# VectorE's order inside a Householder step, from the root to the dot products

## The chip, the core and the metric

The kernel runs on one core of one Trainium2 chip. The metric is the device time of one launch in microseconds, median of several runs.

## What is computed

A graph network of four layers works on x (16 x 512 x 128) and an adjacency matrix (512 x 512), with a residual sum and a layer norm after each. The third layer needs all eigenvectors of the normalized Laplacian:

```
deg = jnp.sum(A, axis=0) + jnp.sum(A, axis=1) - jnp.diagonal(A)
L_norm = d_inv_sqrt[:, None] * (jnp.diag(deg) - A) * d_inv_sqrt[None, :]
_, U = jnp.linalg.eigh(L_norm)
agg = jnp.einsum('mn,bnd->bmd', U.T, features)
h = jax.nn.relu(agg @ W1 + b1)
return jnp.einsum('nm,bmd->bnd', U, h @ W2 + b2)
```

The kernel finds them in three stages: it brings the 512 x 512 matrix to tridiagonal form with Householder reflections, finds the eigenvalues and eigenvectors of that form, and applies the reflections backwards. The change lies in the first stage. Beside it the kernel computes pieces of the first layer, whose graph convolution does not depend on the eigenvectors.

## The kernel before

Function `tridiagonal` makes 510 Householder steps, one after another, in 16 panels of 32 (the last has 30). In a panel the matrix itself stays as it was at the panel's start; each step corrects what it reads by the pairs (v, w) of the panel's earlier steps, and the matrix is updated at the panel's end. The 512 columns stand as C = 4 groups of 128 on the 128 partitions. A step works on the n groups that are left: n is 4 in panels 0 to 3, 3 in panels 4 to 7, 2 in panels 8 to 11 and 1 in panels 12 to 15. Below, j is the step's number in its panel; what VectorE multiplies and sums over earlier pairs grows with j and n.

A step passes through four engines, each with its own instruction queue, in program order:

- ScalarE takes the root of the column's squared norm (L828). VectorE then works through a row of small operations: q = 1/root (L414), the sign (L415), q2 (L417), half_alpha (L419), nb (L427, written into `off_panel`), h (L429, written into `tau_panel`), prod (L403 into `prod_x`, the products with earlier pairs), v (L433), ae_new (L403 into `ae_terms`), tau = 1/h (L437), inv_nb = 1/nb (L439), corr (L442), ae (L444), v_corr_ae (L450), v_y (L453), y_base (L455) and pp (L457; with n = 1 it is L461), the partial dot products. prod has to wait for the coefficients of the earlier pairs, which TensorE makes (L683).
- TensorE sums pp over the partitions (L735; with n = 1 it is L738, with v as its weights). VectorE meanwhile does y (L464), prod_e (L403), y_scaled (L474), ae_old (L480, out to `ae_terms`) and y_kept (L483), and then makes the next column x (L488) from TensorE's sum, from y_kept and from GpSimd's x_scaled (L577, then L578), which needs inv_nb and tau.
- ScalarE waits for tau, scales v by it (L833), halves that (L836) and then copies the next column of the matrix into `prod_e` (L839). ae_old reads this copy.
- After x come xx and its sum (L494, L497), TensorE's sum of the norm (L672, L675 with n below 3), and the root of the next step.

Steps are tied by semaphores. `mark` counts each VectorE operation in `dve_did`, and `after("name")` lets VectorE wait until the named operation of its own has ended, since an operation may start before the one ahead of it has finished.

From panel 3 on each step also hosts one piece of the graph convolution: TensorE runs it between the step's matrix products and its dot product (L631 to L657), and ScalarE moves a finished piece out after the root.

Of the kernel before, what the change touches and what calls it, by code (L numbers as in the profile page):

```python
# [8 lines left out]
ALU = mybir.AluOpType  # L9
ACT = mybir.ActivationFunctionType  # L10
AX = mybir.AxisListType
ds = bass.ds

P = 128
# [193 lines left out]

NB = 32
DELTA = 2.0 ** -50  # L210
HOSTS = range(3, 16)
WEIGHT_LOADS = 23
HALF = (slice(0, N // 2), slice(N // 2, N))

# [1 line left out]
def tridiagonal(nc, k):  # L216
# [11 lines left out]
    with ExitStack() as ctx:  # L228
# [80 lines left out]
        size_ready = sem("size_ready")  # L309
        largest_ready = sem("largest_ready")  # L310
        block = ctx.enter_context(nc.Block())
        q, q2, sgn, inv_nb, tau, k2, half_alpha = (sc[:, i:i + 1] for i in range(7))
        v1, v2 = totals[:, 0:1], totals[:, 1:2]
        panels = [(p, p * NB, min(NB, HOUSE - p * NB), p * NB // P) for p in range(N // NB)]
        pos = {}

        def window(c, start, steps):
            return vwv[:, c].rearrange("p j t -> p (j t)")[:, 8 + start:8 + start + 4 * steps]

        def norm_of(n):  # L320

# [3 lines left out]
        def _(dve):  # L325
            did = [0]

            def mark(ins, *name):

                did[0] += 1  # L330
                ins.then_inc(dve_did, 1)
                pos[name] = did[0]

            def after(*name):
                dve.wait_ge(dve_did, pos[name])
# [53 lines left out]
            def step(j, row, c0, last):  # L389
# [11 lines left out]
                def scaled(out, first_pair, count, by):  # L401

                    return dve.tensor_tensor(out.rearrange("p c (j t) -> p c j t", t=2),  # L403
                                             vwv[:, c0:C, 2 + first_pair:2 + first_pair + count, 0:2],
                                             by.rearrange("p (j t) -> p j t", t=2).unsqueeze(1).broadcast_to([P, n, count, 2]),
                                             ALU.mult)
# [8 lines left out]
                mark(dve.tensor_scalar(sgn, alpha, 0.0, 0.5, ALU.is_ge, ALU.subtract), "sgn")  # L415
                after("q")
                mark(dve.scalar_tensor_tensor(out=q2, in0=q, scalar=s, in1=root[:], op0=ALU.mult, op1=ALU.add), "q2")  # L417
                after("sgn")
                mark(dve.tensor_tensor(half_alpha, sgn, alpha, ALU.mult), "half_alpha")  # L419
                if j == 0:  # L420
                    dve.wait_ge(panel_kept, row // NB)
                    dve.wait_ge(column_ready, row + 1)
# [2 lines left out]
                    pair_terms()  # L425
                after("q2")
                mark(dve.tensor_tensor(nb, q2, sgn, ALU.mult), "nb")  # L427
                after("half_alpha")
                mark(dve.scalar_tensor_tensor(out=h, in0=q2, scalar=half_alpha, in1=s, op0=ALU.mult, op1=ALU.add), "h")  # L429
                if j and n > 2:  # L430
                    pair_terms()
                after("nb")
                mark(dve.scalar_tensor_tensor(out=v[:, c0:C], in0=e, scalar=nb, in1=x, op0=ALU.mult, op1=ALU.add), "v")  # L433
                if j:
                    mark(scaled(ae_terms[:, c0:C, 1:1 + 2 * new], j - new, new, coef[:, 2 * j:2 * j + 2 * new]), "ae_new")
                after("h")
                mark(dve.reciprocal(tau, h), "tau", row)  # L437
                dve.wait_ge(e_ready, row + 1)
                mark(dve.reciprocal(inv_nb, nb), "inv_nb", row)  # L439
                if j:  # L440
                    after("prod")
                    mark(dve.tensor_reduce(corr, prod[:, c0:C, 0:2 * j], AX.X, ALU.add), "corr")  # L442
                    after("ae_new")
                    mark(dve.tensor_reduce(ae, ae_terms[:, c0:C, 0:1 + 2 * new], AX.X, ALU.add), "ae", row)  # L444
                else:
                    mark(dve.memset(corr, 0.0), "corr")
                after("corr")
                if n > 1:
                    after("ae", row)
                    mark(dve.tensor_tensor(v_y_ae[:, :, c0:C, PARTS], corr_ae[:, :, c0:C],  # L450
                                           v[:, c0:C].unsqueeze(1).broadcast_to([P, 2, n]), ALU.mult), "v_corr_ae")
                    dve.wait_ge(product_ready, row + 1)
                    mark(dve.tensor_tensor(v_y_ae[:, 0, c0:C, 0:PARTS], product[:, c0:C, :],  # L453
                                           v[:, c0:C].unsqueeze(2).broadcast_to([P, n, PARTS]), ALU.mult), "v_y")
                    mark(dve.tensor_reduce(y[:, c0:C], product[:, c0:C, :], AX.X, ALU.add), "y_base")  # L455
                    after("v_y")
                    mark(dve.tensor_reduce(pp_sum[:], v_y_ae[:, :, c0:C, :].rearrange("p t c i -> p t (c i)"), AX.X, ALU.add),  # L457
                         "pp", row)
                else:
                    dve.wait_ge(product_ready, row + 1)  # L460
                    mark(dve.tensor_tensor(corr, product[:, c0, 0:1], corr, ALU.add), "pp", row)  # L461
                if n > 1:
                    after("y_base")
# [128 lines left out]
        def _(pe):  # L592
# [107 lines left out]
            for p, base, steps, c0 in panels:  # L700
                n = C - c0
                for j in range(steps):
                    row = base + j
                    x_slot = j % 2
                    if row:
                        pe.wait_ge(e_ready, row)
                        pe.wait_ge(vt_ready, row)
                    if 2 <= j < steps - 1:
                        if j > 2:
                            pe.wait_ge(dve_did, pos["prod_e", row])  # L710
                        row_of(row + 1, j - 1)
                    if j:
                        pe.wait_ge(dve_did, pos["x" if n <= 2 else "xx", row])
                    norm(j, c0)
                    if j == 0:
                        pe.wait_ge(dve_did, pos["split", p] if n > 1 else pos["changed", p, C - 1])
                    if n > 1:
                        if row:
                            pe.wait_ge(parts_ready, row)
                        middle = c0 + (1 if n > 2 else 0)  # L720
                        if n > 2:
                            products(c0, range(c0, middle))
                        if j:
                            coefs(row, j)
                        products(c0, range(middle, C)).then_inc(product_ready, 1)
                    else:
                        if j:
                            coefs(row, j)
                        pe.matmul(product[:, c0, 0:1], A[:, c0, c0 * P:N], vwv[:, c0, x_slot, 1:2],
                                  start=True, stop=True).then_inc(product_ready, 1)  # L730
                    if p in HOSTS:
                        next(beside, None)
                    if n > 1:
                        pe.wait_ge(dve_did, pos["pp", row])
                        pe.matmul(totals[:, 0:2], k.ones[:], pp_sum[:], start=True, stop=True).then_inc(dot_ready, 1)  # L735
                    else:
                        pe.wait_ge(dve_did, pos["pp", row])
                        pe.matmul(totals[:, 0:2], v[:, c0:C].broadcast_to([P, P]), corr_ae[:, :, c0], start=True, stop=True)\  # L738
                            .then_inc(dot_ready, 1)
# [20 lines left out]
        def _(act):  # L760
# [57 lines left out]
            for p, base, steps, c0 in panels:  # L818
                n = C - c0
                casts(p, c0, None)  # L820
                for j in range(steps):
# [5 lines left out]
                    act.wait_ge(norm_ready, row + 1)  # L827
                    act.activation(root[:], norm_of(n)[:, 0:1], ACT.Sqrt, bias=tiny[:]).then_inc(root_ready, 1)  # L828
                    act.copy(vwv[:, c0:C, 1 - j % 2, 2], first[:, c0:C, row + 1]).then_inc(e_ready, 1)
                    if p in HOSTS:  # L830
                        next(beside, None)
                    act.wait_ge(dve_did, pos["tau", row])
                    act.activation(vwv[:, c0:C, 2 + j, 0:3:2], v[:, c0:C].unsqueeze(2).broadcast_to([P, n, 2]), ACT.Copy,  # L833
# [1496 lines left out]
```

## Time and profile before

| | |
|---|---|
| median of 3 runs | 4095.76 us (4094.0 to 4096.33) |
| the profiled execution | 4098.32 us, its span in the trace 4096.6 us |
| busy in the span | PE 83%, DVE 79%, ACT 36%, POOL 24% |
| Householder steps | 510, first VectorE operation at 56.2 us, last step's at 2338.1 us |

The profiler lists each instruction with start and length. PE is TensorE's matmul, PEld its weight load, DVE is VectorE, ACT ScalarE, POOL GpSimd. The Householder steps take more than half of the span, and the engines' busy shares say little about them, as every step is one chain through several engines.

### The profile page before, as it was taken

To read this page: it belongs to the slowest core of one execution; us is meant where nothing else is said; L and a number is where in the kernel's file an instruction comes from. 1 tells how busy PE (TensorE), PEld (TensorE's weight loads), DVE (VectorE), ACT (ScalarE), POOL (GpSimd) and SP (SyncE) were. 2 spreads that over 40 slices of the span, in tenths; PEclk is the share of its full clock that TensorE was granted. 3 is DMA by queue.
4 is the path that set the end of the run, shared out by engine and by line. 5 is a ranking of instruction groups with operands and counts; after the bars stand their busy time and mean duration, and the time that the engine had idled before them with its cause. 6 is when DMAs were issued, how large, how long until landed. Compare 5 with 4: busy or idle time off the path is not lost. (4 is left out here: it accounts for less than half of the span.)

```text
span 4096.6 us, 70753 instructions
## 1 busy us (share of the span) xinstructions
PE 3383.5 (83%) x18245; PEld 2331.9 (57%) x18245; DVE 3255.4 (79%) x19948; ACT 1474.9 (36%) x5505; POOL 989.2 (24%) x3537
## 2 busy tenths in 40 slices
PE   3666678888888988899999879899868999779975
PEld 3555665666666776677777633443334666545633
DVE  6988988888888877777777799998899999723375
ACT  1232333333333333333333266454565111343305
POOL 2322322323333333332222255334600000000000
PEclk9955555555555555555555599899988999879967
DMA  3000000000000000000000000000000000000001
GB/s 84 2 2 2 2 2 2 1 1 2 1 1 1 1 1 1 1 1 1 1 1 1 1 1 1 1 1 1 1 1 1 1 1 1 1 0 1 1 0 42
DMA packets 14162, 17.19 MB, mean 4 GB/s; under 512 B 407, under 2 KB 10046, under 8 KB 13758
## 3 DMA queue, kind: packets, MB, share of 16 engines
q1 hardware_dynamic: 13758, 12.67, 1.1%
q8 instruction: 148, 2.42, 0.3%
q14 instruction: 256, 2.10, 0.2%
HBM read 8.47 MB, written 4.19 MB: 3 GB/s over the span
## 5 line engine op out<-in xcount | busy, mean ns | idle before, releaser
L577 POOL TENSOR_SCALAR x_scaled<-vwv,sc 128x4 f32<-128x4 f32 (+3 forms) x510 | 177.6, 348 | 1107.6 <-DVE corr_ae L442 535.4
L735 PEld LDWEIGHTS totals<-pp_sum,ones 128*128 128x128 f32 x768 | 191.7, 310 | 355.7 <-DVE pp_sum L457 352.8
L1434 DVE SCALAR_TENSOR_TENSOR lanes<-lanes,rows,piv 128x60 f32<-128x60 f32 x1536 | 362.5, 283 | 6.2 <-DVE piv L1456 0.5
L833 ACT ACTIVATE vwv<-v,sc 128x8 f32<-128x8 f32 (+3 forms) x510 | 152.4, 299 | 584.5 <-DVE sc L437 584.5
L735 PE MATMUL totals<-pp_sum,ones 128*128 128x2 f32 x768 | 224.7, 362 | 166.0 <-DVE pp_sum L457 162.0
L1442 DVE SCALAR_TENSOR_TENSOR piv<-piv,off,lanes 128x60 f32<-128x60 f32 x1536 | 359.0, 271 | 0.0
L683 PE MATMUL on_all<-x_on_pairs_sum,ones 128*128 128x4 f32 (+30 forms) x988 | 306.6, 404 | 50.8 <-ACT x_on_pairs_sum L846 24.0
L694 PEld LDWEIGHTS product<-x_parts,A_parts 128*128 128x128 f16 x7424 | 327.3, 115 | 37.2 <-DVE A_parts L385 23.7
L1088 PE MATMUL gate_ps<-h_sb,u 128*128 128x512 f32 (+1 forms) x504 | 315.5, 733 | 23.3 <-ACT gate L1258 23.2
L694 PE MATMUL product<-x_parts,A_parts 128*128 128x3 bf16 x7424 | 302.0, 168 | 24.2 <-DVE A_parts L385 22.7
L683 PEld LDWEIGHTS on_all<-x_on_pairs_sum,ones 128*128 128x128 f32 x988 | 247.5, 311 | 75.0 <-ACT x_on_pairs_sum L846 35.6
L687 PE MATMUL on_all<-vwv,first 128*128 128x2 f32 (+28 forms) x924 | 282.5, 396 | 0.0
L672 PE MATMUL totals<-xx_sum,ones 128*128 128x2 f32 x512 | 147.9, 358 | 130.4 <-DVE xx_sum L497 87.7
L842 ACT CAST x_parts<-vwv 128x4 bf16<-128x4 f32 (+2 forms) x384 | 77.4, 202 | 486.1 <-DVE vwv L488 486.1
L687 PEld LDWEIGHTS on_all<-vwv,first 128*128 128x128 f32 x924 | 251.9, 332 | 0.0
L846 ACT ACTIVATE x_on_pairs_sum<-vwv,first 128x4 f32<-128x4 f32 (+1 forms) x494 | 147.1, 298 | 280.4 <-DVE vwv L500 280.4
L672 PEld LDWEIGHTS totals<-xx_sum,ones 128*128 128x128 f32 x512 | 128.0, 308 | 165.9 <-DVE xx_sum L497 118.3
L675 PE MATMUL change<-vwv 128*128 128x2 f32 x764 | 201.9, 357 | 9.1 <-DVE sc L491 8.5
L675 PEld LDWEIGHTS change<-vwv 128*128 128x128 f32 x764 | 182.8, 319 | 29.1 <-issue 10.0
L488 DVE SCALAR_TENSOR_TENSOR vwv<-x_scaled,totals,y_scaled 128x4 f32<-128x4 f32 (+3 forms) x510 | 116.2, 228 | 99.8 <-PE totals L735 45.0
L414 DVE RECIPROCAL sc<-root 128x1 f32<-128x1 f32 x510 | 83.1, 163 | 133.7 <-ACT root L828 128.3
L1258 ACT ACTIVATE gate<-gate_ps,gate_bias 128x512 f32<-128x512 f32 (+1 forms) x252 | 152.6, 634 | 92.9 <-PE gate_ps L1093 79.7
(531 smaller groups left out, 8776.5 us busy)
## 6 DMA issues: line engine op xcount, KB each, us to landing
out_dram<-x_sb SPq DMA_DIRECT2D x4, 1024.0 KB, 7.0
adj_sb<-adj_dram SPq DMA_DIRECT2D x1, 1024.0 KB, 5.9
alpha<-L_gnn_alpha_train_dram SPq DMA_DIRECT2D x1, 256.0 KB
w<-L_gnn_Wg_dram SPq DMA_DIRECT2D x2, 64.0 KB
w<-L_gnn_W_dram SPq DMA_DIRECT2D x2, 64.0 KB
edge_row<-L_gnn_src_dram SPq DMA_DIRECT2D x1, 128.0 KB
edge_row<-L_gnn_dst_dram SPq DMA_DIRECT2D x1, 128.0 KB
x_sb<-x_dram SPq DMA_DIRECT2D x4, 0.5 KB, 10.5
```

The lines of the kernel that those rows point to most:

```text
L577: link(pool.tensor_scalar(x_scaled[:, c0:C], x, tau, inv_nb, ALU.mult, ALU.mult))
L672: pe.matmul(norm_of(n), k.ones[:], xx_sum[:], start=True, stop=True).then_inc(norm_ready, 1)
L675: last = pe.matmul(norm_of(n), vwv[:, c, j % 2, 1:2].broadcast_to([P, P]), vwv[:, c, j % 2, 1:3], start=(c == c0), stop=(c == C - 1))
L683: pe.matmul(coef[:, 0:used], k.ones[:], on_pairs_sum[:, 0:used], start=True, stop=True).then_inc(coef_ready, 1)
L687: pe.matmul(row_e[:, 0:2 * count].rearrange("p (j t) -> p j t", t=2), first[:, c, row:row + 1].broadcast_to([P, P]), vwv[:, c, 2:2 + count ...
L694: last = pe.matmul(product[:, r, 0:PARTS], parts[:, i, c, r * P:(r + 1) * P], x_parts[:, c, :], start=(c == c0 and i == 0), stop=(c == C - ...
L735: pe.matmul(totals[:, 0:2], k.ones[:], pp_sum[:], start=True, stop=True).then_inc(dot_ready, 1)
L833: act.activation(vwv[:, c0:C, 2 + j, 0:3:2], v[:, c0:C].unsqueeze(2).broadcast_to([P, n, 2]), ACT.Copy, scale=tau).then_inc(vt_ready, 1)
L1088: last = pe.matmul(here.rearrange("p (b w) -> p b w", w=u.nw), wih_t[:, w + g, :], windows(u), start=True, stop=(u.t == 0))
L1258: act.activation(gate[:, u.slot, g, 0:u.size], gate_bank(u, p), FUNCS[g], bias=k.gate_bias[:, w + g:w + g + 1]).then_inc(free, 1)
L1434: pair(dve.scalar_tensor_tensor(out=term[:, way, :], in0=flat, scalar=rows[:, way, row:row + 1], in1=poly[:, b, way, s + 1, :], op0=ALU.su ...
L1442: pair(dve.scalar_tensor_tensor(out=poly[:, b, way, s + 2, :], in0=poly[:, b, way, s, :], scalar=off2[:, way, row:row + 1], in1=term[:, wa ...
```

## The change

Between q2 and pp VectorE's operations stand in a new order, and one is gone. half_alpha is no longer made; h is now nb times alpha plus s instead of q2 times half_alpha plus s, so it needs nb, and it stands behind v and ae_new. tau, which needs h, and inv_nb move behind. v_y now comes ahead of v_corr_ae, and pp waits for v_corr_ae where it waited for v_y. The choice of the steps that host a piece of the convolution is written as a function, and gives the same steps as before (`p >= 3`, since `j >= 0` always holds).

```
-HOSTS = range(3, 16)
+HOSTS_FROM, HOST_STEP = 3, 0
...
+        def hosts(p, j, n):
+
+            return p >= HOSTS_FROM and (n < C or j >= HOST_STEP)
...
-                after("sgn")
-                mark(dve.tensor_tensor(half_alpha, sgn, alpha, ALU.mult), "half_alpha")
...
                 mark(dve.tensor_tensor(nb, q2, sgn, ALU.mult), "nb")
-                after("half_alpha")
-                mark(dve.scalar_tensor_tensor(out=h, in0=q2, scalar=half_alpha, in1=s, op0=ALU.mult, op1=ALU.add), "h")
                 if j and n > 2:
                     pair_terms()
                 after("nb")
                 mark(dve.scalar_tensor_tensor(out=v[:, c0:C], in0=e, scalar=nb, in1=x, op0=ALU.mult, op1=ALU.add), "v")
                 if j:
                     mark(scaled(ae_terms[:, c0:C, 1:1 + 2 * new], j - new, new, coef[:, 2 * j:2 * j + 2 * new]), "ae_new")
+                mark(dve.scalar_tensor_tensor(out=h, in0=nb, scalar=alpha, in1=s, op0=ALU.mult, op1=ALU.add), "h")
+                if j:
+                    after("ae_new")
+                    mark(dve.tensor_reduce(ae, ae_terms[:, c0:C, 0:1 + 2 * new], AX.X, ALU.add), "ae", row)
+                    after("prod")
+                    mark(dve.tensor_reduce(corr, prod[:, c0:C, 0:2 * j], AX.X, ALU.add), "corr")
+                else:
+                    mark(dve.memset(corr, 0.0), "corr")
                 after("h")
                 mark(dve.reciprocal(tau, h), "tau", row)
-                dve.wait_ge(e_ready, row + 1)
-                mark(dve.reciprocal(inv_nb, nb), "inv_nb", row)
-                if j:
-                    after("prod")
-                    mark(dve.tensor_reduce(corr, prod[:, c0:C, 0:2 * j], AX.X, ALU.add), "corr")
-                    after("ae_new")
-                    mark(dve.tensor_reduce(ae, ae_terms[:, c0:C, 0:1 + 2 * new], AX.X, ALU.add), "ae", row)
-                else:
-                    mark(dve.memset(corr, 0.0), "corr")
-                after("corr")
+                dve.wait_ge(product_ready, row + 1)
                 if n > 1:
-                    after("ae", row)
+                    mark(dve.tensor_tensor(v_y_ae[:, 0, c0:C, 0:PARTS], product[:, c0:C, :],
+                                           v[:, c0:C].unsqueeze(2).broadcast_to([P, n, PARTS]), ALU.mult), "v_y")
+                    after("corr")
                     mark(dve.tensor_tensor(v_y_ae[:, :, c0:C, PARTS], corr_ae[:, :, c0:C],
                                            v[:, c0:C].unsqueeze(1).broadcast_to([P, 2, n]), ALU.mult), "v_corr_ae")
-                    dve.wait_ge(product_ready, row + 1)
-                    mark(dve.tensor_tensor(v_y_ae[:, 0, c0:C, 0:PARTS], product[:, c0:C, :],
-                                           v[:, c0:C].unsqueeze(2).broadcast_to([P, n, PARTS]), ALU.mult), "v_y")
+                    dve.wait_ge(e_ready, row + 1)
+                    mark(dve.reciprocal(inv_nb, nb), "inv_nb", row)
                     mark(dve.tensor_reduce(y[:, c0:C], product[:, c0:C, :], AX.X, ALU.add), "y_base")
-                    after("v_y")
+                    after("v_corr_ae")
                     mark(dve.tensor_reduce(pp_sum[:], v_y_ae[:, :, c0:C, :].rearrange("p t c i -> p t (c i)"), AX.X, ALU.add),
                          "pp", row)
                 else:
-                    dve.wait_ge(product_ready, row + 1)
+                    dve.wait_ge(e_ready, row + 1)
+                    mark(dve.reciprocal(inv_nb, nb), "inv_nb", row)
+                    after("corr")
                     mark(dve.tensor_tensor(corr, product[:, c0, 0:1], corr, ALU.add), "pp", row)
```

VectorE's queue in a step with n = 3 (panel 4, j = 5), from h to pp, before. `off_panel` holds nb, `tau_panel` h, `sc` the small scalars, and a wait for `tri_dve_did` is one for VectorE's own earlier operation:

```order
L429 SCALAR_TENSOR_TENSOR tau_panel<-sc,totals 128x1 [waits tri_dve_did]
L403 TENSOR_TENSOR prod_x<-vwv,on_all 128x3x10 [waits coef_ready]
L433 SCALAR_TENSOR_TENSOR v<-vwv,off_panel 128x3 [waits tri_dve_did]
L403 TENSOR_TENSOR ae_terms<-vwv,on_all 128x3x4
L437 RECIPROCAL sc<-tau_panel 128x1 [waits tri_dve_did]
L439 RECIPROCAL sc<-off_panel 128x1 [waits e_ready]
L442 TENSOR_REDUCE corr_ae<-prod_x 128x3 [waits tri_dve_did]
L444 TENSOR_REDUCE corr_ae<-ae_terms 128x3 [waits tri_dve_did]
L450 TENSOR_TENSOR v_y_ae<-corr_ae,v 128x2x3 [waits tri_dve_did]
L453 TENSOR_TENSOR v_y_ae<-product,v 128x3x3 [waits product_ready]
L455 TENSOR_REDUCE y<-product 128x3
L457 TENSOR_REDUCE pp_sum<-v_y_ae 128x2 [waits tri_dve_did]
```

The same place in the changed kernel:

```order
L407 TENSOR_TENSOR prod_x<-vwv,on_all 128x3x10 [waits coef_ready]
L433 SCALAR_TENSOR_TENSOR v<-vwv,off_panel 128x3 [waits tri_dve_did]
L407 TENSOR_TENSOR ae_terms<-vwv,on_all 128x3x4
L436 SCALAR_TENSOR_TENSOR tau_panel<-off_panel,totals 128x1
L439 TENSOR_REDUCE corr_ae<-ae_terms 128x3 [waits tri_dve_did]
L441 TENSOR_REDUCE corr_ae<-prod_x 128x3 [waits tri_dve_did]
L445 RECIPROCAL sc<-tau_panel 128x1 [waits tri_dve_did]
L448 TENSOR_TENSOR v_y_ae<-product,v 128x3x3 [waits product_ready]
L451 TENSOR_TENSOR v_y_ae<-corr_ae,v 128x2x3 [waits tri_dve_did]
L454 RECIPROCAL sc<-off_panel 128x1 [waits e_ready]
L455 TENSOR_REDUCE y<-product 128x3
L457 TENSOR_REDUCE pp_sum<-v_y_ae 128x2 [waits tri_dve_did]
```

h went from ahead of prod to behind ae_new; tau and inv_nb went behind both sums, and inv_nb is now the third operation ahead of pp.

VectorE's queue in a step with n = 1 (panel 12, j = 9), from v to ae_old, before:

```order
L433 SCALAR_TENSOR_TENSOR v<-vwv,off_panel 128x1 [waits tri_dve_did]
L403 TENSOR_TENSOR ae_terms<-vwv,on_all 128x4
L437 RECIPROCAL sc<-tau_panel 128x1 [waits tri_dve_did]
L439 RECIPROCAL sc<-off_panel 128x1 [waits e_ready]
L442 TENSOR_REDUCE corr_ae<-prod_x 128x1 [waits tri_dve_did]
L444 TENSOR_REDUCE corr_ae<-ae_terms 128x1 [waits tri_dve_did]
L461 TENSOR_TENSOR corr_ae<-product,corr_ae 128x1 [waits product_ready,tri_dve_did]
L403 TENSOR_TENSOR prod_e<-vwv,on_all 128x16 [waits row_ready2]
L474 SCALAR_TENSOR_TENSOR y_scaled<-corr_ae,sc,below 128x1 [waits tri_dve_did]
L480 TENSOR_REDUCE ae_terms<-prod_e 128x1 [waits tri_dve_did,column_ready]
```

The same place in the changed kernel:

```order
L433 SCALAR_TENSOR_TENSOR v<-vwv,off_panel 128x1 [waits tri_dve_did]
L407 TENSOR_TENSOR ae_terms<-vwv,on_all 128x4
L436 SCALAR_TENSOR_TENSOR tau_panel<-off_panel,change 128x1
L439 TENSOR_REDUCE corr_ae<-ae_terms 128x1 [waits tri_dve_did]
L441 TENSOR_REDUCE corr_ae<-prod_x 128x1 [waits tri_dve_did]
L445 RECIPROCAL sc<-tau_panel 128x1 [waits tri_dve_did]
L461 RECIPROCAL sc<-off_panel 128x1 [waits e_ready,product_ready]
L463 TENSOR_TENSOR corr_ae<-product,corr_ae 128x1 [waits tri_dve_did]
L407 TENSOR_TENSOR prod_e<-vwv,on_all 128x16 [waits row_ready2]
L476 SCALAR_TENSOR_TENSOR y_scaled<-corr_ae,sc,below 128x1 [waits tri_dve_did]
```

tau stood right behind ae_new and now stands behind h and both sums; the number of operations from v to pp went from 7 to 8, as h came in.

## Rows read from the trace of the kernel before

**Rows 1.** Costliest groups, L735: busy, mean ns of one, idle before and its releaser

```profile
L735 PEld LDWEIGHTS totals<-pp_sum,ones 128*128 128x128 f32 x768 | 191.7, 310 | 355.7 <-DVE pp_sum L457 352.8
```

**Rows 2.** VectorE, timeline, n = 3, panel 5, j = 4: start us, length us

```profile
868.59 0.16 DVE L414 RECIPROCAL sc<-root 128x1 f32<-128x1 f32 x1 [0.40 <-ACT root L828]
...
868.79 0.22 DVE L417 SCALAR_TENSOR_TENSOR sc<-sc,totals,root 128x1 f32<-128x1 f32 x1
...
869.04 0.16 DVE L427 TENSOR_TENSOR off_panel<-sc 128x1 f32<-128x1 f32 x1
869.12 0.21 DVE L429 SCALAR_TENSOR_TENSOR tau_panel<-sc,totals 128x1 f32<-128x1 f32 x1
869.25 0.17 DVE L403 TENSOR_TENSOR prod_x<-vwv,on_all 128x24 f32<-128x24 f32 x1
869.33 0.22 DVE L433 SCALAR_TENSOR_TENSOR v<-vwv,off_panel 128x3 f32<-128x3 f32 x1
...
869.75 0.16 DVE L444 TENSOR_REDUCE corr_ae<-ae_terms 128x3 f32<-128x15 f32 x1
870.01 0.21 DVE L450 TENSOR_TENSOR v_y_ae<-corr_ae,v 128x6 f32<-128x6 f32 x1
870.14 0.15 DVE L453 TENSOR_TENSOR v_y_ae<-product,v 128x9 f32<-128x9 f32 x1
...
870.33 0.18 DVE L457 TENSOR_REDUCE pp_sum<-v_y_ae 128x2 f32<-128x24 f32 x1
...
871.28 0.23 DVE L488 SCALAR_TENSOR_TENSOR vwv<-x_scaled,totals,y_scaled 128x3 f32<-128x3 f32 x1 [0.25 <-PE totals L735]
```

**Rows 3.** VectorE, timeline, n = 4, panel 1, j = 20

```profile
309.77 0.21 DVE L429 SCALAR_TENSOR_TENSOR tau_panel<-sc,totals 128x1 f32<-128x1 f32 x1
310.04 0.32 DVE L403 TENSOR_TENSOR prod_x<-vwv,on_all 128x160 f32<-128x160 f32 x1
...
311.11 0.17 DVE L450 TENSOR_TENSOR v_y_ae<-corr_ae,v 128x8 f32<-128x8 f32 x1
...
312.21 0.15 DVE L483 SCALAR_TENSOR_TENSOR y_scaled<-vwv,y_scaled 128x4 f32<-128x4 f32 x1
312.40 0.23 DVE L488 SCALAR_TENSOR_TENSOR vwv<-x_scaled,totals,y_scaled 128x4 f32<-128x4 f32 x1
```

**Rows 4.** TensorE, timeline, the same step: the coefficients

```profile
309.38 0.63 PE L683 MATMUL on_all<-x_on_pairs_sum,ones 128*128 128x44 f32 x2
```

**Rows 5.** All engines, timeline, n = 2, panel 9, j = 6

```profile
1471.37 0.14 DVE L439 RECIPROCAL sc<-off_panel 128x1 f32<-128x1 f32 x1
...
1471.61 0.35 POOL L577 TENSOR_SCALAR x_scaled<-vwv,sc 128x2 f32<-128x2 f32 x1 [1.66 <-DVE corr_ae L442]
1471.76 0.21 DVE L450 TENSOR_TENSOR v_y_ae<-corr_ae,v 128x4 f32<-128x4 f32 x1
...
1472.04 0.20 POOL L578 TENSOR_TENSOR x_scaled<-x_scaled,below 128x2 f32<-128x2 f32 x1
...
1473.02 0.23 DVE L488 SCALAR_TENSOR_TENSOR vwv<-x_scaled,totals,y_scaled 128x2 f32<-128x2 f32 x1 [0.26 <-PE totals L735]
```

**Rows 6.** All engines, timeline, n = 1, panel 15, j = 10

```profile
2268.16 0.16 DVE L437 RECIPROCAL sc<-tau_panel 128x1 f32<-128x1 f32 x1
...
2268.79 0.17 ACT L839 COPY prod_e<-A 128x1 f32<-128x1 f32 x1
...
2269.00 0.17 DVE L480 TENSOR_REDUCE ae_terms<-prod_e 128x1 f32<-128x19 f32 x1
...
2269.09 0.16 DVE L483 SCALAR_TENSOR_TENSOR y_scaled<-vwv,y_scaled 128x1 f32<-128x1 f32 x1
...
2269.44 0.22 DVE L488 SCALAR_TENSOR_TENSOR vwv<-x_scaled,totals,y_scaled 128x1 f32<-128x1 f32 x1 [0.19 <-PE totals L738]
```

**Rows 7.** VectorE's pp and TensorE's dot product, timeline, n = 1, panel 13, j = 10

```profile
2032.70 0.16 DVE L461 TENSOR_TENSOR corr_ae<-product,corr_ae 128x1 f32<-128x1 f32 x1
...
2033.53 0.59 PE L738 MATMUL totals<-corr_ae,v 128*128 128x2 f32 x2
```

More of the change, by code:

```diff
@@ L311, in tridiagonal @@
         block = ctx.enter_context(nc.Block())
-        q, q2, sgn, inv_nb, tau, k2, half_alpha = (sc[:, i:i + 1] for i in range(7))
+        q, q2, sgn, inv_nb, tau, k2 = (sc[:, i:i + 1] for i in range(6))
         v1, v2 = totals[:, 0:1], totals[:, 1:2]
@@ L730, in _ @@
                                   start=True, stop=True).then_inc(product_ready, 1)
-                    if p in HOSTS:
+                    if hosts(p, j, n):
                         next(beside, None)
@@ L829, in _ @@
                     act.copy(vwv[:, c0:C, 1 - j % 2, 2], first[:, c0:C, row + 1]).then_inc(e_ready, 1)
-                    if p in HOSTS:
+                    if hosts(p, j, n):
                         next(beside, None)
```

## The prediction

> **What bounds the kernel now.** I read the page's costliest groups first. TensorE's dot product waits for VectorE's pp: its weight load stood idle for 355.7 us, of which 352.8 us ended with pp [rows 1]. So in these steps the path runs through VectorE from the root to pp, then through TensorE back to x, and everything behind x (norm, root) hangs on x. Next I read the timeline of single steps at each width n. In the step with n = 3, counted from the root's reciprocal at 868.59, v starts at 0.74, pp at 1.74 and x at 2.69 us; VectorE idles 0.25 us just before x, for TensorE [rows 2]. Whatever moves x moves the step's end by as much, as nothing behind x changes.
>
> Three rules for VectorE's queue can be read from these rows. **A**: an operation that waits for nothing new starts 0.08 us before the end of the one ahead (h 869.12 + 0.21 - 0.08 = 869.25, where prod starts). **B**: one that waits for a VectorE result starts 0.03 to 0.04 us after that result's end (q2 ends at 869.01, nb starts at 869.04). **C**: v_corr_ae, which has two waits in the code, starts 0.10 us after ae's end (869.91 to 870.01) [rows 2]. The extra 0.07 is what a second wait costs.
>
> **The change, part by part, n of 2 and more.**
>
> *half_alpha goes.* For n of 3 and 4 this is worth nothing by itself: nb waits for q2's end anyway (rule B), and half_alpha lay in that gap [rows 2].
>
> *h leaves the place before prod.* h holds the queue for 0.13 us (rule A). Now prod can start 0.08 after nb's start, at 0.53 instead of 0.66, and v at nb's end plus 0.04, that is 0.65 instead of 0.74: 0.09 us won. This holds only where the coefficients are there. In the step with n = 4 and j = 20 the queue was free for prod at 309.90, but prod started at 310.04 [rows 3], right behind the coefficients, which ended at 310.01 [rows 4]. There prod, and v with it, stay where they are, and this part gives nothing. With n = 2, prod stands ahead of nb, and both half_alpha's place and h's are saved before v only as far as nb's result lets it: 0.04 us where the coefficients are early.
>
> *From v to pp.* Before, two stalls stood here. v_corr_ae started 0.26 after ae began, where rule A would give 0.08: 0.18 lost. pp waited for v_y, 0.03 to 0.04 beyond rule A [rows 2]. In the new order h comes in (0.13 more), ae waits for ae_new, which by then has just ended (0.00 to 0.02), v_corr_ae has one wait for corr, two operations back, and pp has inv_nb and y_base between itself and its input. So both stalls go, and the queue alone sets pp: -0.18 - 0.04 + 0.13 = -0.09; with ns-exact lengths -0.10 to -0.11. For the new h, both scalar and addend lie in PSUM; I take its length as unchanged.
>
> *What x gets of it.* The step with n = 3, j = 4: -0.09 - 0.11 = -0.20. With n = 4, j = 20, VectorE's own queue rather than TensorE ends the wait: y_kept ends at 312.36 and x starts at 312.40 [rows 3]; all of that queue moves up with pp, less one spacing (y_scaled no longer waits quite as little behind prod_e), so x gains 0.09.
>
> *inv_nb and tau come later.* inv_nb was over at 1471.51 in the step with n = 2; GpSimd started x_scaled 0.10 later, its two operations were over at 1472.24, and x came at 1473.02: 0.78 us of room [rows 5]. Now inv_nb starts 0.46 later and x 0.15 earlier, which leaves 0.17. The shortest time from x_scaled's end to x that I find anywhere is 0.09, so it stays hidden, by 0.08 to 0.2 us. tau starts 0.2 to 0.4 later. ScalarE's three operations behind it have the room with n of 2 and more, by 0.03 to 0.1 us ahead of ae_old, which itself has more.
>
> **n = 1.** No such room here. prod is held by the coefficients in every step, so v moves by 0.01 at most. From v to pp there was no stall (pp waited for corr alone), so h only adds, and pp comes 0.07 later. And ae_old is held by the column copy: copy's end 2268.96, ae_old 2269.00; the copy follows tau through ScalarE's queue, 0.63 after tau's start [rows 6]. tau stood 0.20 behind v, now 0.48 (ae_new 0.13, h 0.07, ae 0.13, corr 0.07, tau 0.08): 0.27 later net. So ae_old starts at 2269.27, y_kept ends at 2269.52, x starts at 2269.56 instead of 2269.44: **0.12 lost**, growing with j as ae_old's sum does. Only in some 27 of 115 steps is it free: those that host one of two late pieces, where TensorE's dot product starts at 2033.53, long after pp's end at 2032.86, so that x comes late anyway [rows 7].
>
> **The sum.** I replayed all steps with rules A to C on each operation's own start and length. Replaying the old order gives the measured x within 0.01 us at every width. The new order gives, as a mean over j = 1 to 30, for x:
>
> - n = 4: -0.134 us (-0.21 for j below 8, -0.09 for j from 16), 124 steps: -16.6
> - n = 3: -0.139 (-0.17 and -0.10), 124 steps: -17.2
> - n = 2: -0.125 (-0.14 and -0.11), 124 steps: -15.5
> - n = 1: +0.084 (+0.04 and +0.12), 122 steps: +10.2
> - j = 0, without sums over pairs, but with h behind v: +0.04, 16 steps: +0.6
>
> Sum -38.5 us. The profiled execution took 4098.3 us, so 4059.8; the median of the runs lies 2.6 us below the profiled execution, so **4057 us**.
>
> **A rule weighed.** The rows show that an extra wait costs: v_corr_ae comes 0.10 behind its input, nb 0.03 [rows 2]. The Trainium skill, VectorE: DVE Perf Modes, § Rules for kernel authors, advises to minimize the number of chained operations and not the semaphores, and § The DRAIN you can't avoid reports the same total with and without semaphores. By that rule this change saves half_alpha alone and the rest of the order is worth nothing; the first rival below is that case. Another page, Perfetto Trace Analysis, § Identifying Dependency Chains, says that an instruction with several waits may have extra semaphore instructions inserted ahead of it; the 0.10 agrees.
>
> **The rivals.**
>
> *Only the operation that goes counts* (6%). If starts are spaced by the engine alone and the stall before v_corr_ae is its own, the gain is one place in the queue, 0.07 us, on the 372 steps with n of 2 and more: -26; with n = 1 at +10: 4082. Against it: half_alpha lay under q2, and L450 alone shows the wider gap.
>
> *n = 1 loses nothing* (10%). If ScalarE has the copy ready as before, pp's +0.07 is partly under a hosted piece: +1 instead of +10, so 4048. Against it: the copy's end and ae_old's start are 0.04 apart [rows 6].
>
> *GpSimd in VectorE's way* (14%). v_corr_ae took 0.21 while GpSimd's x_scaled ran [rows 5], and 0.17 where it did not [rows 3]. GpSimd's four operations now start some 0.45 later, so the last lies beside x, k2 or xx, which are on the path. At 0.04 each for one or two of them, on 372 steps: +15 to +30, less some 5 that v_corr_ae wins, so 4067 to 4082. The Trainium skill, Advanced Engine Details and Errata, § GPSIMD Details, says that the two engines share an SBUF interface and conflict where a VectorE operation has two SBUF inputs.
>
> *ScalarE's branch sets every width: slower* (4%). tau, and all that ScalarE does behind it, is 0.3 to 0.4 later. If ae_old and y_kept came 0.15 us later than in my replay in every step, the replay gives +1 us, that is no gain; at 0.25 it gives +44 us, 4140. It decides from about 0.16 on. For it speaks n = 1, where this is already the bound; against it, 0.03 to 0.1 us of room at L480 and 0.1 more at x with n of 2 and 3.
>
> *x_scaled too late* (4%): the same through GpSimd. With 0.15 more than I count the gain falls to 28 us (4067), with 0.2 to 9 us.
>
> **How the numbers follow.** My forecast, 4052 to 4064, has 60%; about 2% are left for what I don't see. The range takes in the cheap end of n = 1 and the dear end of GpSimd: **4044 to 4082**. A measurement here tells 0.2%, 8 us, from nothing. Faster by more: the forecast, the first three rivals and most of the last, 92%; same 4%, slower 4%.
>
> **What would show it.** In the profile after: with n = 3, j = 4, v at 0.65, pp at 1.53 and x at 2.49 after the root's reciprocal; no gap beyond rule A between corr and pp; with n = 4, j = 20, prod still behind L683 and x only 0.09 earlier; with n = 1, ae_old right behind the column copy, x at 2.43 in place of 2.30 in the step of [rows 6], and the span from panel 12 on about 10 us longer, while panels 0 to 11 are 49 us shorter. I am wrong if v_corr_ae still shows a gap, if x with n of 2 and more waits for x_scaled or the column copy, or if x, k2 or xx have grown.

## The result and the profile after

The changed kernel takes 4058.1 us (median of 4 runs, 4056.47 to 4059.08) beside 4094.9 for the kernel before on the same chip: ratio 0.991, 95% interval 0.9892 to 0.9927. The forecast was 4057 us, range 4044 to 4082.

The profiled execution has a span of 4057.3 us. Summed from root's reciprocal to root's reciprocal in both traces (after minus before, by width):

| | n = 4 | n = 3 | n = 2 | n = 1 | sum |
|---|---|---|---|---|---|
| forecast, us | -16.6 | -17.2 | -15.5 | +10.2 | -38.5 with j = 0 |
| traces, us | -15.0 | -17.9 | -17.3 | +11.7 | -38.5 |

First the page's group for the dot product, which answers to [rows 1]: busy, mean ns, idle before.

```profile
L737 PEld LDWEIGHTS totals<-pp_sum,ones 128*128 128x128 f32 x768 | 192.4, 311 | 295.1 <-DVE pp_sum L457 289.9
```

TensorE waits 289.9 us for pp where it waited 352.8. Next VectorE's timeline in the step of [rows 2], n = 3, panel 5, j = 4 (start, length):

```profile
847.07 0.17 DVE L418 RECIPROCAL sc<-root 128x1 f32<-128x1 f32 x1 [0.40 <-ACT root L830]
...
847.61 0.17 DVE L407 TENSOR_TENSOR prod_x<-vwv,on_all 128x24 f32<-128x24 f32 x1
847.72 0.22 DVE L433 SCALAR_TENSOR_TENSOR v<-vwv,off_panel 128x3 f32<-128x3 f32 x1
...
848.14 0.17 DVE L441 TENSOR_REDUCE corr_ae<-prod_x 128x3 f32<-128x24 f32 x1
...
848.36 0.16 DVE L451 TENSOR_TENSOR v_y_ae<-corr_ae,v 128x6 f32<-128x6 f32 x1
...
848.57 0.17 DVE L457 TENSOR_REDUCE pp_sum<-v_y_ae 128x2 f32<-128x24 f32 x1
...
849.51 0.25 DVE L490 SCALAR_TENSOR_TENSOR vwv<-x_scaled,totals,y_scaled 128x3 f32<-128x3 f32 x1 [0.18 <-PE totals L737]
```

Counted from 847.07, v starts at 0.65, pp at 1.50, x at 2.44 us (before 0.74, 1.74, 2.69). From corr to pp each start follows the last by 0.06 to 0.09: no stall is left. v_corr_ae is also shorter, 0.16 for 0.21; GpSimd's x_scaled, which ran beside it before, now starts later, with y.

The step of [rows 3], n = 4, panel 1, j = 20:

```profile
299.38 0.16 DVE L418 RECIPROCAL sc<-root 128x1 f32<-128x1 f32 x1
...
300.18 0.32 DVE L407 TENSOR_TENSOR prod_x<-vwv,on_all 128x160 f32<-128x160 f32 x1 [0.18 <-PE on_all L685]
...
302.29 0.15 DVE L485 SCALAR_TENSOR_TENSOR y_scaled<-vwv,y_scaled 128x4 f32<-128x4 f32 x1
...
302.48 0.23 DVE L490 SCALAR_TENSOR_TENSOR vwv<-x_scaled,totals,y_scaled 128x4 f32<-128x4 f32 x1
```

prod still waits for the coefficients, and x follows the end of y_kept (302.44) by 0.04: the bounds are the forecast's. x stands at 3.10 after the reciprocal, before it stood at 3.16. The step of [rows 6], n = 1, panel 15, j = 10, all engines:

```profile
2225.16 0.16 DVE L418 RECIPROCAL sc<-root 128x1 f32<-128x1 f32 x1 [0.31 <-ACT root L830]
...
2226.45 0.15 DVE L445 RECIPROCAL sc<-tau_panel 128x1 f32<-128x1 f32 x1
...
2227.07 0.18 ACT L841 COPY prod_e<-A 128x1 f32<-128x1 f32 x1
...
2227.28 0.17 DVE L482 TENSOR_REDUCE ae_terms<-prod_e 128x1 f32<-128x19 f32 x1 [0.31 <-ACT prod_e L841]
2227.37 0.17 DVE L485 SCALAR_TENSOR_TENSOR y_scaled<-vwv,y_scaled 128x1 f32<-128x1 f32 x1
...
2227.57 0.23 DVE L490 SCALAR_TENSOR_TENSOR vwv<-x_scaled,totals,y_scaled 128x1 f32<-128x1 f32 x1
```

tau is followed 0.62 later by the column copy, ae_old stood idle 0.31 us for it, and y_kept and x follow at once: x at 2.41 after the reciprocal, 2.30 before. Over the whole trace, ae_old's line says what ended VectorE's idle time before it (us, times):

```profile
  ACT prod_e L841: 35.2, 116
```

Before, the copy ended 0.3 us, once.

### The profile page after: what moved, and what is told of

Same layout as the page of the kernel before. It is cut to its first block and busy times, and to the rows that moved or that the text cites. A ratio compares the mean times of both kernels' runs of the same rounds, so it can differ in the third digit from the quotient of the medians.

```text
span 4057.3 us, 69859 instructions
## 1 busy us (share of the span) xinstructions
PE 3390.9 (84%) x18245; PEld 2329.1 (57%) x18245; DVE 3226.7 (80%) x19438; ACT 1483.1 (37%) x5505; POOL 982.0 (24%) x3537
## 5 line engine op out<-in xcount | busy, mean ns | idle before, releaser
L579 POOL TENSOR_SCALAR x_scaled<-vwv,sc 128x4 f32<-128x4 f32 (+3 forms) x510 | 177.5, 348 | 1302.4 <-DVE y L455 858.2
L737 PEld LDWEIGHTS totals<-pp_sum,ones 128*128 128x128 f32 x768 | 192.4, 311 | 295.1 <-DVE pp_sum L457 289.9
L677 PE MATMUL change<-vwv 128*128 128x2 f32 x764 | 201.7, 357 | 11.2 <-DVE sc L493 8.2
L1564 DVE SCALAR_TENSOR_TENSOR piv<-rec,neg,piv 128x4 f32<-128x4 f32 x1022 | 179.0, 217 | 0.0
```

The costliest lines, as they stand in the source:

```text
L579: link(pool.tensor_scalar(x_scaled[:, c0:C], x, tau, inv_nb, ALU.mult, ALU.mult))
L677: last = pe.matmul(norm_of(n), vwv[:, c, j % 2, 1:2].broadcast_to([P, P]), vwv[:, c, j % 2, 1:3], start=(c == c0), stop=(c == C - 1))
L1564: pair(dve.scalar_tensor_tensor(out=piv[:, row + 1, way, :], in0=rec[:, way, :], scalar=sq[:, row + 1, way:way + 1], in1=piv[:, row + 1, w ...
```

## The experiments

Each ratio is taken against runs of the kernel before from the same session. For h alone, one wait less, half_alpha back and the old order at n = 1 these have a median of 4096.4 us, for the others 4095.8. Sums by width are made as above, against the trace of before.

**h alone.** The kernel before, with only half_alpha dropped and h moved:

```
-                mark(dve.tensor_tensor(half_alpha, sgn, alpha, ALU.mult), "half_alpha")
-                mark(dve.scalar_tensor_tensor(out=h, in0=q2, scalar=half_alpha, in1=s, ...), "h")
...
                     mark(scaled(ae_terms[:, c0:C, 1:1 + 2 * new], ...), "ae_new")
+                mark(dve.scalar_tensor_tensor(out=h, in0=nb, scalar=alpha, in1=s, ...), "h")
                 after("h")
                 mark(dve.reciprocal(tau, h), "tau", row)
```

> The kernel before with one part of the change alone: half_alpha gone, h made from nb and placed directly behind ae_new, with tau, inv_nb, corr, ae in their old order behind it. Theory (VectorE's in-order queue with rules A to C, replayed on the trace of before): v comes 0.09 us earlier with n of 3 and 4 where the coefficients are early, but tau then stands directly behind h and blocks the queue until h's result is there, 0.25 us instead of 0.08, and this stall is paid in every step: x moves by +0.21 us at n = 4, +0.18 at n = 3, +0.22 at n = 2, +0.16 at n = 1, so +94 us, 4189 us. Rival (the gain is that of one operation fewer, wherever h stands): -26 to 0 us, 4069 to 4095 us.

4208.6 us, ratio 1.0274 (1.026 to 1.0288), +30.2, +32.1, +30.0 and +21.4 us by width. The same step as [rows 2] there:

```profile
905.88 0.17 DVE L414 RECIPROCAL sc<-root 128x1 f32<-128x1 f32 x1 [0.40 <-ACT root L825]
...
906.53 0.22 DVE L429 SCALAR_TENSOR_TENSOR v<-vwv,off_panel 128x3 f32<-128x3 f32 x1
...
906.75 0.21 DVE L432 SCALAR_TENSOR_TENSOR tau_panel<-off_panel,totals 128x1 f32<-128x1 f32 x1
906.99 0.16 DVE L434 RECIPROCAL sc<-tau_panel 128x1 f32<-128x1 f32 x1
...
907.79 0.18 DVE L454 TENSOR_REDUCE pp_sum<-v_y_ae 128x2 f32<-128x24 f32 x1
```

v comes at 0.65 as in the changed kernel, but tau waits out h (906.96 to 906.99), and pp stands at 1.91 instead of 1.74. So one part of the change, without the reorder that gives h's result time to arrive, costs 112 us; the reorder is what pays. At n = 3 the sum holds an item that nothing in my account had; the next runs show it.

**One wait less.** The kernel before, v_corr_ae waiting for ae alone:

```
-                after("corr")
                 if n > 1:
-                    after("ae", row)
+                    after("ae", row) if j else after("corr")
...
                 else:
+                    after("corr")
```

At j = 0 corr is the later one, and v_corr_ae waits for that; n = 1 keeps its wait for corr.

> The kernel before with v_corr_ae waiting once, for ae alone, where it waited for corr and then for ae (ae is the later of the two, so nothing is left out). No operation moves. Theory: the second wait costs 0.066 us of the path at every n of 2 and more; v_corr_ae then starts 0.04 us behind ae's end instead of 0.10; x -0.066 at n = 4, -0.058 at n = 3, -0.064 at n = 2, 0 at n = 1: -23 us, 4072 us. Rival (a semaphore wait costs nothing beside the engine's own spacing; the gap before v_corr_ae is its own): 0 us, 4095 us, and the gap stays 0.10.

4081.3 us, ratio 0.9965 (0.9951 to 0.9978): -7.0, +1.2, -9.7 and 0.0 us. So a second wait does cost, 0.06 to 0.08 us a step at n = 4 and 2. At n = 3 the dot product starts 0.07 us earlier too, and in three steps of four so does x; what takes the gain away sits in the fourth, as the next run shows.

**half_alpha back.** The changed kernel with the old half_alpha computed in its old place, read by nobody:

```
                 mark(dve.scalar_tensor_tensor(out=q2, ...), "q2")
+                after("sgn")
+                mark(dve.tensor_tensor(half_alpha, sgn, alpha, ALU.mult), "half_alpha")
```

> The changed kernel with half_alpha made again in its old place, behind q2, and used by nobody. Theory: it lies under q2's result, which nb waits for, so nothing at n of 3 and 4; at n = 2 it stands ahead of prod and costs 0.01 us where the coefficients are early; +2 us on the changed kernel, 4060 us. Rival (only the operation that goes counts): the gain goes back with it, +26 us, 4084 us.

4067.3 us, ratio 0.9927 (0.9915 to 0.994). Against the changed kernel +0.8, +8.7, +0.7 and +0.2 us: nothing at three widths, as expected, and 9 us at n = 3, which neither theory has. The timeline at n = 3, panel 4, j = 6 and then j = 7, VectorE (y_kept and x of each, then k2):

```profile
713.26 0.15 DVE L487 SCALAR_TENSOR_TENSOR y_scaled<-vwv,y_scaled 128x3 f32<-128x3 f32 x1
713.61 0.23 DVE L492 SCALAR_TENSOR_TENSOR vwv<-x_scaled,totals,y_scaled 128x3 f32<-128x3 f32 x1 [0.20 <-PE totals L739]
...
717.37 0.15 DVE L487 SCALAR_TENSOR_TENSOR y_scaled<-vwv,y_scaled 128x3 f32<-128x3 f32 x1
718.34 0.23 DVE L492 SCALAR_TENSOR_TENSOR vwv<-x_scaled,totals,y_scaled 128x3 f32<-128x3 f32 x1 [0.82 <-PE totals L739]
718.48 0.21 DVE L495 SCALAR_TENSOR_TENSOR sc<-off_panel,totals 128x1 f32<-128x1 f32 x1
```

In j = 6 x follows the start of the dot product by 0.72. In j = 7 the dot product started at 717.26, so x was due at 717.98, and came at 718.34. At n = 3 x is late by the same 0.35 us in j = 3, 7, 11 ... 27 of all four panels, 28 steps in all, in this run and in both above, and in no other step. What is common: with VectorE's records numbered from 0 through the whole trace, semaphore waits included, x in j = 7 is number 4415, and each late one is 63 modulo 128. A step at n = 3 has 32 records in these three kernels, 33 in the kernel before and 31 in the changed one, so only in the three does that number fall on the same operation again and again.

Not every record with this number is late. Where an operation has more than one semaphore to wait for, a wait can stand in VectorE's queue as a record of its own; x has one right ahead of it in every step (DVEq is VectorE's queue):

```profile
L491 DVEq EVENT_SEMAPHORE  x510: 49/50/2406, 57.9 to 2311.7; - x170
```

In the ten traces of this case, n of 2 and more, I took the operations right behind such a wait that normally follow it within 0.1 us. All 145 that are number 63 modulo 128 start over 0.3 us late (median 0.35), and none of the 10223 others does. Two to six places behind such a wait the delay shrinks, to nothing in many cases, and from the seventh place on number 63 is never late by more than 0.04 us. So the delay belongs to a place in the stream, and it shows only close behind a wait that stands alone.

**Seven ahead.** half_alpha back, and seven memsets of one scalar once, ahead of panel 4; and the same in the run with one wait less:

```
+                if p == 4:
+                    for i in range(7):
+                        if i:
+                            after("filler")
+                        mark(dve.memset(k2, 0.0), "filler")
```

> The changed kernel with the unused half_alpha back in its old place (4067.3 us), plus seven one-element memsets once, on VectorE ahead of panel 4. The trace of that kernel shows x 0.35 us late in every fourth step at n = 3 alone: in steps j = 3, 7, 11 ... 27, with nothing on any engine that it waits for, and x is then each time VectorE's record number 63, counted modulo 128 over the whole program; a step at n = 3 has 32 records there, so that the 128th always falls on the same instruction. Theory (every 128th instruction of VectorE comes 0.35 us late, and what it costs hangs on which instruction it is): with seven records more ahead of it the late one at n = 3 is prod_e, 17th in the step, for which nobody waits; x is late in none of these steps, n = 3 gives back 28 times 0.33 = 9 us, and the time is 4058.5 us. Rival (the delay belongs to x, to the longer step or to the graph convolution's pieces, not to a place in VectorE's stream): 4067 to 4068 us, x late in every fourth step as before.

> The kernel before with v_corr_ae waiting for ae alone (4081.3 us; my estimate for it had been 4072), plus the same seven memsets ahead of panel 4. Its steps at n = 3 have 32 records on VectorE as well. Theory (the 128th instruction): x is late in none of the 28 steps of n = 3 where it was, the lost 9.7 us come back, and the time is 4071.5 us, which is what a wait of 0.07 us less in each step of n >= 2 gives. Rival (at n = 3 the second wait was hidden anyway): 4081 us, no change from the seven memsets.

4062.9 us (4058.6 to 4065.7; ratio 0.9919, 0.9905 to 0.9932) and 4070.1 us (ratio 0.9938, 0.9926 to 0.9951). At n = 3 the traces give 8.5 and 10.1 us back. The step j = 7 of panel 4 with half_alpha and the seven (pp, y, the dot product, x):

```profile
719.50 0.17 DVE L459 TENSOR_REDUCE pp_sum<-v_y_ae 128x2 f32<-128x24 f32 x1
719.63 0.19 DVE L468 TENSOR_TENSOR y<-y,corr_ae 128x3 f32<-128x3 f32 x1
...
720.03 0.50 PEld L744 LDWEIGHTS totals<-pp_sum,ones 128*128 128x128 f32 x2 [0.23 <-DVE prod_e L407]
...
720.75 0.23 DVE L492 SCALAR_TENSOR_TENSOR vwv<-x_scaled,totals,y_scaled 128x3 f32<-128x3 f32 x1 [0.47 <-PE totals L744]
```

x follows the dot product by 0.72 again. Number 63 modulo 128 is now y, not prod_e as I had expected, and it is not late either: it starts 0.12 after pp, as in the steps around, since no wait stands alone near ahead of it. So the seven do not move a delay to where nobody waits, they move the number to a place where the delay does not show. That a place in the stream decides is shown in both kernels: seven cheap instructions, ahead of panel 4 and up to 127 steps away from x, take its delay away.

For the second kernel the median fell by 11.2 us, where 9.7 were expected. For the first it fell by 4.4 us and not by 9. Its trace enters the first step 1.4 us later, is 1.7 us longer at n = 4, ahead of the memsets, and 3.9 us longer behind the last step. That last part, in which no edit changes anything, takes 1754.7 to 1760.0 us in the ten traces; I take the missing 4 us for such a spread between executions, which is not shown.

The page's DMA queues show what may feed it. One of two instruction queues, in the kernel before (packets, MB):

```profile
q14 instruction: 256, 2.10, 0.2%
```

The same queue in the changed kernel:

```profile
q14 instruction: 249, 2.04, 0.2%
```

VectorE has 22403 records before and 21509 after, 894 fewer, 7.0 times 128, and this queue 7 packets fewer; with half_alpha back, 510 more records and 253 packets. So each packet of this queue, 8.2 KB, seems to bring 128 instructions of VectorE, and the late one comes at a fixed place in each 128. That the one causes the other fits these counts, but no run shows it. The Trainium skill, Runtime: NRT & Kernel Launch, § Instruction fetch mechanics, has the sequencer refill its buffer in blocks of 16 KiB, 256 instructions, at a cost mostly hidden. "Mostly hidden" agrees with these traces. The 256 does not: the packets here hold half of that, and x is late at every 128th record; the measurement decides.

**The old order at n = 1.** The changed kernel, with half_alpha, h and the order of before for n = 1:

```
+                if n == 1:
+                    after("half_alpha")
+                    mark(dve.scalar_tensor_tensor(out=h, in0=q2, scalar=half_alpha, ...), "h")
...
+                if n > 1:
                     mark(dve.scalar_tensor_tensor(out=h, in0=nb, scalar=alpha, ...), "h")
```

> The changed kernel with the old order (half_alpha, h ahead of v, tau and inv_nb ahead of the sums) in the steps with n = 1 only; n of 2 and more as changed. Theory: the new order costs +0.084 us in each of the 122 steps with n = 1, so this gives 10 us back: 4048 us, -49 to -50 us on before. Rival (n = 1 doesn't matter, the span there differs for another reason): 4058 us as the changed kernel.

4044.7 us, ratio 0.9873 (0.9859 to 0.9886), n = 1 back to 462.4 us, to the tenth what it was before. The loss at n = 1 is real and separate: -13.4 us beside the changed kernel's median, where the expectation had 10.

**The copy first.** The changed kernel, ScalarE's column copy ahead of its wait for tau:

```
+                    if j and j + 1 < steps:
+                        act.wait_ge(dve_did, pos["ae_old", row])
+                        act.copy(prod_e[:, c0:C, 0], A[:, c0:C, row + 2]).then_inc(column_ready, 1)
                     act.wait_ge(dve_did, pos["tau", row])
```

> The changed kernel with ScalarE's copy of A's column placed ahead of its wait for tau, in the steps j >= 1. By my replay of the steps ae_old and y_kept, which end last at n = 1, no longer follow tau's chain on ScalarE, the loss at n = 1 falls from 0.08 to 0.03 us a step, some 7 us in all, and n >= 2 hardly moves: 4050 us. Rival (the copy is not what makes x late at n = 1, the chain of tau, v times tau and GpSimd's x_scaled is): 4058 us as the changed kernel. Slower than 4058 if the copy now stands ahead of v times tau on ScalarE when tau is early: 331 ns activation pushed by up to 0.18 us.

4053.1 us, ratio 0.9894 (0.9881 to 0.9908); n = 1 loses 5.3 us instead of 11.7. The same step as [rows 6] there:

```profile
2218.30 0.19 ACT L836 COPY prod_e<-A 128x1 f32<-128x1 f32 x1
2218.35 0.16 DVE L418 RECIPROCAL sc<-root 128x1 f32<-128x1 f32 x1 [0.30 <-ACT root L830]
...
2220.11 0.17 DVE L482 TENSOR_REDUCE ae_terms<-prod_e 128x1 f32<-128x19 f32 x1
...
2220.40 0.19 POOL L580 TENSOR_TENSOR x_scaled<-x_scaled,below 128x1 f32<-128x1 f32 x1
...
2220.70 0.22 DVE L490 SCALAR_TENSOR_TENSOR vwv<-x_scaled,totals,y_scaled 128x1 f32<-128x1 f32 x1 [0.33 <-POOL x_scaled L580]
```

ae_old no longer waits and x comes 2.35 after the reciprocal, 0.06 sooner than in the changed kernel. It then follows GpSimd's x_scaled (end 2220.59) and TensorE. So the copy was the first bound at n = 1, worth 6.4 us (7 expected). Right behind it stand the later pp and x_scaled, with the 5.3 us that are left. The medians' difference, 5 us, is less than their ranges (4046 to 4057) make certain; the sum over the steps is what shows it.

**Both orders.** Old order at n = 1; for the rest ae_new ahead of prod (`new_terms` issues it), ae ahead of h, and v_y, behind corr, ahead of tau; with n = 2, where prod stood ahead of nb, ae_new takes its place and prod goes behind nb:

```
+                    new_terms()
...
+                        mark(dve.tensor_reduce(ae, ...), "ae", row)
+                    mark(dve.scalar_tensor_tensor(out=h, in0=nb, scalar=alpha, ...), "h")
+                    after("v")
...
+                    mark(dve.tensor_tensor(v_y_ae[:, 0, ...], ...), "v_y")
+                    after("h")
+                    mark(dve.reciprocal(tau, h), "tau", row)
```

> At n >= 2: ae_new ahead of prod, ae ahead of h, and v_y ahead of tau, so that neither corr nor v_corr_ae follows right behind what it reads; h from nb as in the changed kernel. At n = 1 the order and h of the kernel before. By my replay x comes 0.14, 0.14, 0.21 us a step earlier than before at n = 4, 3, 2 where the changed order gives 0.13, 0.14, 0.12, and nothing is lost at n = 1: -62 us, 4033 us. A step has 31, 31, 29 and 26 records at the four widths, as in the kernel with the old order at n = 1 alone, so that the late 128th moves through the step. Rival (x at n = 4 and 3 is already held by y_kept, and GpSimd's x_scaled, which waits for tau, now ends last): 4044 us, as the changed order with the old one at n = 1.

4033.6 us, ratio 0.9846 (0.9833 to 0.986): -15.5, -18.2, -28.7 and +0.1 us, where the expectation, 0.14, 0.14 and 0.21 us on 124 steps each, makes some -17, -17, -26 and 0. It beats both kernels and the one with the old order at n = 1 alone. Against that one the whole gain is at n = 2; the run doesn't tell which of the moves there brings it.

## Why the prediction was right, and where it was not

- **Rules A and B, h's place, v.** v at 0.65 as forecast, prod held by the coefficients at n = 4, j = 20. The replay with these rules also gave -62 us for a new order, measured -62. Right.
- **From v to pp.** 1.50 where 1.53 was forecast; the stalls before v_corr_ae and pp are gone. The 0.03 more fits v_corr_ae's shorter length (0.16 for 0.21 in this step), which I had put at some 5 us only beside a rival.
- **Rule C, a second wait costs 0.07.** Shown by the run with one wait less and the one with the seven ahead of it. In both x comes 0.07 sooner, as the median of the steps without a late x, at each n of 2 and more; with the seven the medians differ by 25.7 us on 372 steps. In VectorE's queue the step has one record less, 32 instead of 33 at n = 3: the second wait stood there as a record of its own. The Trainium skill, Perfetto Trace Analysis, § Identifying Dependency Chains, tells of such inserted instructions for waits on multiple engines; here both waits were for VectorE's own results. The Trainium skill, VectorE: DVE Perf Modes, § Rules for kernel authors, advises to minimize the number of operations and not the semaphores; for a second wait on one operation these runs do not agree.
- **What x gets.** By blocks of j the term was rough. As medians, at n = 4 steps j = 1 to 7 gained 0.25 where I had 0.21. From j = 16 on steps gained 0.07 at n = 4 and 0.07 at n = 3 where I had 0.09 and 0.10. There y_kept sets x, and VectorE's y, which GpSimd's x_scaled now starts beside, has grown:

```profile
L466 DVE TENSOR_TENSOR y<-y,corr_ae x384: 160/189/195, 56.1 to 1817.5; 128x4 f32<-128x4 f32 x64, 128x3 f32<-128x3 f32 x64, 128x2 f32<-128x2 f32 x64
```

(minimum, median, maximum in ns; before, the same operation had a median of 152.) I had kept all lengths. This is like the rival of GpSimd in VectorE's way, in another place, where it costs some 0.03 us and only where y_kept is the bound; no run takes it apart. Nor does running beside GpSimd alone do it: before, y ran in most steps beside GpSimd's L578 or L581 and took 152 ns all the same. And the rival's 0.17 was not a length without x_scaled, whose first part still ran for 0.06 us beside that v_corr_ae; the median was 0.17 before, with it in most steps, and is 0.16 now. x itself went from a median of 228 to 230 ns, at n = 2 to 239, not by the 0.04 of that rival.
- **inv_nb and tau later, hidden.** Right for n of 2 and more: from x_scaled's end to x the median room at n = 2 is 0.19 us, I had 0.17. In the steps j = 0 it is 0.09 to 0.13, but for one, and there x does follow x_scaled.
- **n = 1.** The mechanism was right, the copy held ae_old; the size +11.7 for +10.2. Steps from j = 16 on lost 0.15 where I had 0.12.
- **half_alpha is worth nothing by itself at n = 3 and 4.** True of its length, and wrong as a statement on the kernel: at n = 3 one instruction more a step costs 8.7 us, since it makes 32 of 31. That the change went from 33 records a step to 31 and not to 32 is a thing that no step of mine had looked at, nor was the late record. At n of 2 and more (j = 1 to 30) the steps that hold number 63 modulo 128 are 5.0 us longer in sum than the median of their neighbours before, and 2.6 us after. Before, it cost 0.3 to 0.4 us when it fell on v_corr_ae or v_y, behind v_corr_ae's second wait; after, that wait is gone and so is this cost. So some 2.4 us of the measured gain come from there, and the sum's agreement to 0.1 us is in part luck, as the widths are off by 0.7 to 1.8 us each, two up and two down.
- **"Only the operation that goes counts"** is out by the run with h alone: it drops that operation and is 112 us slower. I had expected +94 for it; the 128th instruction accounts for some 8 of the missing 18, the rest stays open.

## What to carry to other kernels

In a chain of many small operations on one engine, the order can be worth more than the count: put independent operations between a result and its reader, and give each instruction one wait. Replay the queue with start spacings from the trace before trying orders, width by width: the old order was the best of those tried at n = 1, and slower than the changed one and than that of the last run at n of 2 and more. Then look who else hangs on what moved back: here the loss at n = 1 took 11.7 us of the 50 won at the other widths, 6.4 of them through ScalarE's copy behind tau. And where an engine has 32 instructions a step, or another divisor of the block in which its instructions come, look whether the same operation is late again and again, above all one right behind a wait that stands alone. An experiment that adds or drops one instruction measures that too.

## What the runs showed of the hardware

In VectorE's stream one place in each 128 records, 63 modulo 128 counted from the program's start, can start 0.35 us late. It does when a semaphore wait stands alone right ahead of it (145 of 145 in ten traces), less or not at all two to six places behind, and not from the seventh place on. With 31 or 33 records a step the place wanders: at n = 4 before, 30 of the steps j = 1 to 30 hold it, at a cost of 2.2 us in all. With 32 it stays on one operation within a panel. At n = 3 that costs 8 to 10 us when the operation is x, and less than 1 us with the seven memsets ahead; at n = 4 in the same kernels it falls on other operations and costs 2 to 3 us.

Further: a second wait on one VectorE instruction costs 0.07 us. And VectorE's y took 0.19 us where GpSimd's x_scaled (L579) started beside it, and 0.15 in the kernel before, beside other GpSimd operations.
